# Graph layer and mixture of experts in one kernel: last messages unsplit in fp32, carry copies last, expert weights prepared in the round, tile list earlier

### What is the reference?

```python
def gnn(x, heads, tails, rel):                 # x is the layer-normed input
    h_self = x @ W_self.T + b_self
    H_all = jnp.einsum('rod,nd->rno', W_rel, x) + b_rel[:, None, :]    # 16 relations
    agg = segment_sum(H_all[rel, tails], heads) + segment_sum(H_all[rel + R, heads], tails)
    return relu(h_self + agg)

def ffn(x):                                    # x is the layer-normed result of the first
    router_logits = x @ router_w.T
    top_vals, top_idx = jax.lax.top_k(router_logits, 2)
    combine = ...                              # softmax of the two, zero elsewhere
    for wg, wu, wd, ce in experts:             # 16 of them, F = 1024
        out += ce[:, None] * ((silu(x @ wg) * (x @ wu)) @ wd)

x = x + gnn(layernorm(x)); x = x + ffn(layernorm(x))
```

### Which lines change?

Six things change together.

1. The last span's 15 blocks are no longer split: `last_message` multiplies a float32 one-hot (`last_hot`, made ahead on VectorE) with the gathered float32 rows in one matmul. The gathers that reuse a buffer of the last span wait for the matmul.
2. ScalarE's `carry_out` copies come after all five tiles' norms; `high2` copies `xn` instead of evaluating the norm twice; `new_tokens` and `token_lows` alternate.
3. In the round, half of the first expert's gate weights is split, and its up weights are loaded. For that, `stage_up`, `g_hi_sb` and `g_lo_sb` live in both stages, and the round's relation weights lie in their memory.
4. In the expert stage the order of loads changes (half of the second gate, then the first down weights), and ScalarE and VectorE skip the half that is done.
5. The product `p_slots` comes before the second expert's gate product instead of behind it, and its copies come before `up_high(1)`.
6. On VectorE `out_rows` and `list_groups` come before `body(1)` and `list_tiles` before `body(2)`, instead of each behind that body; the load that is far ahead (`ahead`) is issued later, in two parts.

```diff
-            w_nat = sb("w_nat", [P, 2, KC, D], F32, g)
-            wt_hi_sb = sb("wt_hi_sb", [P, 2, KC, D], F32R, g)
-            wt_lo_sb = sb("wt_lo_sb", [P, 2, KC, D], F32R, g)
+            w_nat, wt_hi_sb, wt_lo_sb = [a[:].rearrange("p c f -> p (c f)").rearrange("p (s c d) -> p s c d", s=2, c=KC)
+                                         for a in (stage_up, g_hi_sb, g_lo_sb)]
...
                     sp.dma_start(out[t * TP + MAIN:(t + 1) * TP], x2[MAIN:TP, t]).then_inc(x2_stored, 16)
+                    if t == 2:
+                        sp.wait_ge(w_low, KC * WEIGHTS)
+                        for i in range(2):
+                            sp.dma_start(stage_up[:, 2 * i:2 * i + 2], up_w[0][i]).then_inc(up_loaded, 16)
+                sp.wait_ge(up_loaded, 32)
...
                     if b >= ROWS:
-                        pool.wait_ge(part_lo, b - ROWS + 1)
+                        pool.wait_ge(part_lo if b - ROWS < last_span else block_done, b - ROWS + 1)
...
+                def gate_low(k):
+
+                    at = slice(k % 2 * D, k % 2 * D + D)
+                    dve.wait_ge(gate_hi, k + 1)
+                    v.tensor_tensor(g_lo_sb[:, k // 2, at], stage_gate[:, k // 2, at], g_hi_sb[:, k // 2, at].bitcast(F32), ALU.subtract)
...
-                for b in range(due(PRODUCTS), last_span):
+                left, lasts = range(due(PRODUCTS), last_span), BLOCKS - last_span
+                for k, b in enumerate(left):
                     message(b)
+                    if k < KC:
+                        gate_low(k)
+                    for n in range(lasts * k // len(left), lasts * (k + 1) // len(left)):
+                        v.tensor_scalar(last_hot(last_span + n), seg_iota[:], seg_of[:, last_span + n:last_span + n + 1], None,
+                                        ALU.is_equal).then_inc(last_hot_ready, 1)
                 for t in range(T):
-                    for k in range(last_in_tile):
-                        message(last_span + t * last_in_tile + k)
+                    new_tokens(t)
                     if t:
-                        new_tokens(t - 1)
-                new_tokens(T - 1)
-                for t in range(T):
-                    token_lows(t)
+                        token_lows(t - 1)
+                token_lows(T - 1)
...
-                    s.activation(xn_hi[:, t], x2[:, t], ACT.Identity, bias=shift[:, t:t + 1], scale=rstd[:, t:t + 1]).then_inc(xn_hi_ready, 1)
+
+                def high2(t):
+                    act.wait_ge(ln2_ready, t + 1)
+                    s.copy(xn_hi[:, t], xn[:, t]).then_inc(xn_hi_ready, 1)
...
                 for t in range(T):
-                    for k in range(last_in_tile):
-                        message(last_span + t * last_in_tile + k)
+                    root(t)
+                    normal2(t)
                     if t:
-                        carry_out(t - 1)
-                        root(t - 1)
-                    if t > 1:
-                        x2_copy(t - 2)
-                    if t:
-                        normal2(t - 1)
-                carry_out(T - 1)
-                root(T - 1)
-                x2_copy(T - 2)
-                normal2(T - 1)
+                        x2_copy(t - 1)
+                    high2(t)
                 x2_copy(T - 1)
+                for t in range(T):
+                    carry_out(t)
...
+                def last_message(b):
+
+                    pe.wait_ge(last_hot_ready, b - last_span + 1)
+                    pe.wait_ge(gathered[b % ROWS], nth_round * (16 * BLOCKS // ROWS) + 16 * (b // ROWS + 1))
+                    m.matmul(p_sum[0:TP, tile_of[b]], last_hot(b), rows_sb[:, b % ROWS], start=False, skip_group_check=True,
+                             stop=((b - last_span + 1) % last_in_tile == 0)).then_inc(block_done, 1)
...
-                    load("u", 0, 0)
-                    load("u", 0, 1)
+                    load("g", 1, 0)
                     for part in (slice(0, MAIN), slice(MAIN, TP)):
                         sp.dma_start(token_rows[part], xn[part]).then_inc(ln2_stored, 16)
+                    load("d", 0, 0)
+                    load("d", 0, 1)
...
-                    reload("g", 1, 1)
+                    sp.wait_ge(split_lo["g"], 2)
+                    load("g", 1, 1)
+                    reload("u", 1, 1)
                     sp.wait_ge(shares_ready, 1)
                     sp.dma_start(share_dram[1:N + 1].rearrange("(t p) e -> p t e", p=TP), shares[:, 0]).then_inc(shares_stored, 16)
-                    load("d", 0, 0)
-                    load("d", 0, 1)
-                    reload("u", 1, 1)
...
-                    expert = listed(AHEAD)
                     sp.wait_ge(ln2_stored, 32)
-                    for i in range(2):
-                        sp.dma_start(ahead[i], w_piece("g", expert, i)).then_inc(ahead_loaded[i], 16)
-                    with sp.Fori(3, AHEAD - 2) as e:
+                    for e in range(3, AHEAD - 2):
                         next_tiles(e)
+                        if e < 5:
+                            sp.dma_start(ahead[e - 3], w_piece("g", listed(AHEAD), e - 3)).then_inc(ahead_loaded[e - 3], 16)
...
-                    low("g", 0, 0)
                     places()
                     x_low(0)
                     low("g", 0, 1)
...
                     low("u", 1, 1)
-                    body(1)
                     out_rows()
                     list_groups()
+                    body(1)
+                    list_tiles()
                     body(2)
-                    list_tiles()
...
-                    up_high(1)
                     act.wait_ge(slots_full, 1)
                     s.copy(rows_of_tokens[:], p_slots[:, 2:3]).then_inc(token_rows_ready, 1)
...
                     act.wait_ge(slots_ready, 1)
+                    up_high(1)
...
-                    pe.wait_ge(silu_ready, 2)
-                    pe.wait_ge(xt_lo_ready, 2)
-                    wide_product("g", 1, p_gate)
                     pe.wait_ge(places_ready, 1)
                     for c in range(2 * T):
                         i = m.matmul(p_slots, slot_hot[:, c], tag[:, c].rearrange("p j e -> p (j e)"), start=(c == 0), stop=(c == 2 * T - 1))
                     i.then_inc(slots_full, 1)
+                    pe.wait_ge(silu_ready, 2)
+                    pe.wait_ge(xt_lo_ready, 2)
+                    wide_product("g", 1, p_gate)
```

More of the change, by code:

```diff
@@ L97, in build @@
         stage_gate = sb("stage_gate", [P, KC, F], F32)
+        stage_up = sb("stage_up", [P, KC, F], F32)
+        g_hi_sb = sb("g_hi_sb", [P, KC, F], F32R)
+        g_lo_sb = sb("g_lo_sb", [P, KC, F], F32R)
         before = sb("before", [TP, TP], F16)
@@ L130, in build @@
         scale2_ready, xn_hi_ready = sem("scale2_ready"), sem("xn_hi_ready")
+        up_loaded, gate_hi, last_hot_ready = sem("up_loaded"), sem("gate_hi"), sem("last_hot_ready")
         x2_full, x2_copied, logits_full = sem("x2_full"), sem("x2_copied"), sem("logits_full")
         round_sems = range(steps.num, logits_full.num + 1)
-        assert len(round_sems) == 48 + OUTS
+        assert len(round_sems) == 51 + OUTS
         ln2_stored, gap_ready, exp_ready = sem("ln2_stored"), sem("gap_ready"), sem("exp_ready")
@@ L213, in build @@
             block_at = sb("block_at", [EP, 2, EC], F32, g)
-            lane_hot = sb("lane_hot", [EP, HOT_SETS, HOT, P], F16, g)
-            told_hot = sb("told_hot", [EP, HOT_SETS, HOT, 2 * max(IN_DIR)], F16, g)
+            lane_whole = sb("lane_whole", [P, HOT_SETS, HOT, P], F16, g)
+            told_whole = sb("told_whole", [P, HOT_SETS, HOT, 2 * max(IN_DIR)], F16, g)
+            lane_hot, told_hot = lane_whole[0:EP], told_whole[0:EP]
+            last_hots = [a[:].rearrange("p s k n -> p (s k n)").bitcast(F32) for a in (told_whole, lane_whole)]
             rel_of = sb("rel_of", [P, max(IN_DIR)], F32, g)
@@ L218, in build @@
             row_of = sb("row_of", [P, BLOCKS], I32, g)
-            h_sb = sb("h_sb", [TP, OUTS, D], F32, g)
+            h_whole = sb("h_whole", [P, OUTS, D], F32, g)
+            h_sb = h_whole[0:TP]
             rows_sb = sb("rows_sb", [P, ROWS, D], F32, g)
@@ L227, in build @@
             seg_hot = sb("seg_hot", [P, HOTS, TP], F32R, g)
-            xt2 = w_nat[:, 1].rearrange("p c d -> p (c d)")[:, 0:2 * KC * TP].rearrange("p (b c n) -> p b c n", b=2, c=KC)
+            xt2 = h_whole[:].rearrange("p c d -> p (c d)")[:, 0:2 * KC * TP].rearrange("p (b c n) -> p b c n", b=2, c=KC)
             p_sum = ps("p_sum", [P, T, 512], F32, g)
@@ L248, in build, with last_hot @@
             last_in_tile = SPANS[-1][3]
+            lasts_in_told = HOT_SETS * HOT * max(IN_DIR) // TP
+            def last_hot(b):
+                k = b - last_span
+                a, k = (last_hots[0], k) if k < lasts_in_told else (last_hots[1], k - lasts_in_told)
+                return a[:, k * TP:(k + 1) * TP]
             first_of_tile = [t * SPANS[0][3] for t in range(T)]
@@ L462, in w_rest @@
```

(47 more changed lines are left out.)

### What does the profiler show before the change?

How to read it: one execution, slowest core, us unless ns; L and a number is a source line. 1 busy time by engine, 2 the same in 40 slices (tenths; PEclk the granted TensorE clock), 3 DMA queues, 4 the chain that set the end, 5 groups by cost and what they waited for, 6 DMA issues and landing times. The chain is left out here.

```text
span 778.0 us, 11172 instructions
## 1 busy us (share of the span) xinstructions
PE 716.4 (92%) x3282; PEld 566.2 (73%) x3282; DVE 635.2 (82%) x1298; ACT 461.9 (59%) x648; POOL 304.0 (39%) x279
## 2 busy tenths in 40 slices
PE   5999998999999999999965979589999999999993
PEld 4777776777777777777734758468888888888882
DVE  8898978997898676667667999769999999988980
ACT  3433255543455665565456667278887888778861
POOL 3000077714776777757730042123332222222201
PEclk9999999999999999999966999799999999999998
DMA  7247488856887889867652899979989999999932
GB/s 219 94 134 254 151 270 278 275 180 200 292 271 237 251 291 302 297 197 234 204 161 90 311 400 343 353 233 379 407 281 351 392 370 372 374 393 374 373 106 27
DMA packets 52128, 208.50 MB, mean 268 GB/s; under 512 B 9497, under 2 KB 9894, under 8 KB 36854
## 3 DMA queue, kind: packets, MB, share of 16 engines
q1 hardware_dynamic: 32694, 149.65, 51.5%
q0 software_dynamic: 19392, 58.35, 26.3%
HBM read 180.17 MB, written 27.80 MB: 267 GB/s over the span
## 5 line engine op out<-in xcount | busy, mean ns | idle before, releaser
L364 POOL DMA_INDIRECT rows_sb<-h_dram,row_of x190 | 208.7, 1098 | 181.3 <-DVE row_of L506 86.8
L516 DVE TENSOR_TENSOR rows_lo<-rows_sb,rows_hi 128x512 fp32r<-128x512 f32 x190 | 130.1, 685 | 63.0 <-ACT rows_hi L643 62.8
L637 ACT COPY h_sb<-p_h 125x512 f32<-125x512 f32 x80 | 46.9, 586 | 149.6 <-PE p_h L758 149.6
L770 PE MATMUL p_h<-wt_hi_sb,xt_hi_whole 128*125 128x512 f32 x320 | 128.9, 403 | 0.0
L643 ACT CAST rows_hi<-rows_sb 128x512 fp32r<-128x512 f32 x190 | 108.5, 621 | 33.2 <-DMA rows_sb<-h_dram,row_of 31.3
L771 PE MATMUL p_h<-wt_lo_sb,xt_hi_whole 128*125 128x512 f32 x320 | 127.3, 398 | 0.0
L772 PE MATMUL p_h<-wt_hi_sb,xt_lo_whole 128*125 128x512 f32 x320 | 127.1, 397 | 0.0
L1128 POOL DMA_INDIRECT tokens<-token_dram,rows_of_tokens x15 | 17.1, 1142 | 181.6 <-ACT rows_of_tokens L1388 122.9
L801 PE MATMUL p_sum<-rows_hi,seg_hot 128*125 128x512 f32 x190 | 80.5, 424 | 7.5 <-DVE rows_lo L516 7.2
L1172 DVE TENSOR_TENSOR d_lo_sb<-stage_down,d_hi_sb 128x2048 fp32r<-128x2048 f32 x32 | 71.9, 2287 | 14.5 <-ACT d_hi_sb L1373 14.5
L1172 DVE TENSOR_TENSOR u_lo_sb<-stage_up,u_hi_sb 128x2048 fp32r<-128x2048 f32 x34 | 76.5, 2288 | 3.8 <-ACT u_hi_sb L1373 2.5
(11 more groups left out here) (276 smaller groups left out, 1351.2 us busy)
## 6 DMA issues: line engine op xcount, KB each, us to landing
stage_up<-in_L_ffn_up_w SPq DMA_DIRECT2D x34, 1024.0 KB, 8.0
stage_gate<-in_L_ffn_gate_w SPq DMA_DIRECT2D x32, 1024.0 KB, 8.5
stage_down<-in_L_ffn_down_w SPq DMA_DIRECT2D x32, 1024.0 KB, 7.7
h_dram<-h_sb SPq DMA_DIRECT2D x80, 224.0 KB
w_nat<-in_L_gnn_W_rel SPq DMA_DIRECT2D x16, 1024.0 KB, 8.4
rows_sb<-h_dram,row_of POOLq DMA_INDIRECT x190, 4.9
h_dram<-h_sb SPq DMA_DIRECT2D x80, 26.0 KB
stage_gate<-in_L_ffn_down_w SPq DMA_DIRECT2D x2, 1024.0 KB, 9.2
```

The costliest lines, as they stand in the source:

```text
L364: q.indirect_dma_start(rows_sb[:, b % ROWS], None, h_dram[0:1 + made(n) * TP], bass.IndirectOffsetOnAxis(ap=row_of[:, b:b + 1].bitcast(U32 ...
L516: v.tensor_tensor(rows_lo[:, b % PARTS], rows_sb[:, b % ROWS], rows_hi[:, b % PARTS].bitcast(F32), ALU.subtract).then_inc(part_lo, 1)
L637: s.copy(h_sb[:, i % OUTS], p_h[0:TP, i % 2]).then_inc(h_taken, 1)
L770: m.matmul(o, xt_hi[:, dc, at], wt_hi_sb[:, j % 2, dc], start=(dc == 0), stop=False)
```

### How fast was the old version?

| what | value |
|---|---|
| median of 3 runs | 779.17 us (778.86 to 781.76) |
| the profiled execution | 779.79 us, span 778.0 us |
| mean granted clock of TensorE | 0.968 of full |
| TensorE (PE) busy | 716.4 us, 92% |
| VectorE (DVE) busy | 635.2 us, 82% |
| ScalarE (ACT) busy | 461.9 us, 59% |
| GpSimd (POOL) busy | 304.0 us, 39% |
| DMA | 208.50 MB, 268 GB/s over the span |

### What happened to the run time?

Faster: a run takes 2.5% less time than it did.

| | before | after |
|---|---|---|
| median | 779.01 us (778.55 to 781.76, 4 runs) | 759.92 us (758.21 to 760.91, 4 runs) |
| ratio | | 0.9745, 95% interval 0.9717 to 0.9774 |
| span of the profiled execution | 778.0 us | 758.2 us |
| VectorE busy | 635.2 us | 626.2 us |
| ScalarE busy | 461.9 us | 452.3 us |

A forecast was written before the change was run, and what follows sets the result against it. From about 387 us to the experts' start, waits rather than any engine's work bound the kernel; TensorE was fully busy behind the list wait. Gains 8 + 5 + 7 = 20, less 1 for transfers, 19 us: 760 us, range 751 to 769.

The forecast's parts named there:

- the end of the round: Last span of the graph layer: without splits TensorE takes rows as they land, round ends about 415 instead of 423, 8 us.
- the list of tiles: Expert stage: an earlier list removes most of TensorE's 8.9 us wait, costs 4.1 us of VectorE; 6 us plus 1 from clock.
- the start of the experts: Up to the third expert's gate product: up weights and slot product moved forward bring token rows sooner, 5 us gained.
- transfers: Deduction from the summed gains for transfers already at full share, 1 us.
- each float32 message: End of the round: a float32 matmul of 512 columns replaces a 0.47 us pair, allowed 0.47 to 0.93 us at full clock.
- the late carry copies: End of the round: ScalarE's five late copies, 0.58 us each, push its end to about 415, after logits near 412.
- the clock: Expert stage, with the earlier list of tiles: 1 us more gained from the clock, beside the 6 us.
- worst case: Float32 messages at half clock, 1.9 us each, hold the round to 428; transfers absorb the rest: 784 us; slower 0.04.

### Why was the prediction right?

The prediction gave 760 us, range 751 to 769, and 759.92 was measured. Two of its three places of gain were right, the end of the round and the list of tiles, and so was the total, but that it came within 0.1 us is luck: the terms were 8 us for the end of the round, 5 for the start of the experts and 7 for the list of tiles, less 1 for transfers, and in the profiles the lead of the changed kernel grew by 6.6, 1.1 and 12.1 us over these three stretches, with nothing taken off by transfers. The errors cancel.

**What made the kernel faster.** Two stops. First, VectorE worked out the list of tiles only after the third expert's inputs, and TensorE stood 8.9 us for it; when the list came, two loads of 1 MB went out together with an addition of output rows, which then took 9.7 us to land. Put back together, VectorE's old order with the late list and the early loads cost 12.0 us of the 19.1 (771.9 instead of 759.92): 8.0 for the order (767.92), 4.0 for the loads. Second, the splits of the last messages stood between the tiles' norms at the end of the graph layer; with the old end put back the kernel took 766.34 us, 6.4 more. That makes 18.4 of 19.1 us, by undoing one part at a time from the changed kernel. The 0.7 us that are left are within the spread of the runs; the weights prepared in the round and the moved slot product were not undone by themselves.

**The end of the round, forecast 8 us, measured 6.4.** The mechanism was right: without splits the tiles follow the gathers, each float32 message costs 0.86 us (forecast as 0.47 to 0.93, summed at 0.93), and the granted clock rose from 0.70 to 0.95 in this stretch, in which TensorE's busy share rose from 68% to 76% (26.47 of 39.2 us before, 24.82 of 32.6 after). The Trainium skill, page "FP8 and Floating Point Precision", section "TensorE Precision Notes", says that true float32 takes 4 passes through the array. The trace agrees roughly: 0.86 us is 3.7 times the 0.23 us that one fp32r matmul of 512 columns takes in it, and each message stands there as two records.

The forecast had TensorE busy with messages until about 406, the logits near 412 and the round's end at 415; the fifth tile's `x2` (the result of the graph layer) was begun at 408.15, the logits copied at 414.85 and the experts begun at 416.59. What it left out is a collision that the change itself makes: the up weights' 2 MB are issued at 398.80, one microsecond after the last gather (397.68). With that load moved behind the fifth tile the last gather landed in 5.3 us instead of 9.2, the fifth `x2` came at 405.20 and the logits at 411.96, as forecast. It gains nothing in the end (760.15 us), since the round then waits 6.7 us for the load. The forecast also charged 3 us for the late carry copies; with the copies back in their old place the time is the same (759.75 us).

**The start of the experts, forecast 5 us, about 1 measured.** This is the step that failed. It added up waits of TensorE (3.4 us for the tokens, 1.5 for the low half of the second gate) and took them for gain. They did go, but from the start of the experts to the second expert's turn (the transposition of its hidden values, one for each expert) TensorE took 48.5 us after the change and 49.6 before. VectorE sets the pace there. In the windows of this stretch (length, then busy PE, PEld, DVE, ACT, POOL, clock, DMA share, GB/s) it was idle for only 3.9 us before the change and for 4.4 after:

```profile
423.20:472.80 49.60, 40.20 (x182) 31.64 (x183) 45.68 (x83) 34.79 (x34) 11.57 (x6) 0.89 0.93 343
```

```profile
416.60:465.10 48.50, 40.94 (x182) 32.81 (x182) 44.09 (x101) 33.32 (x35) 11.57 (x6) 0.86 0.83 299
```

Of VectorE's own work only half a gate split left (2.3 us), while `out_rows` and `list_groups` (450.55 to 453.71) came ahead of the second expert; the forecast charged VectorE for the list, but not for these two. The other kernels show their price. First a kernel with the list late, in which GpSimd's first addition of output rows does not wait for it, and in which the two stand behind the second expert again, then the changed kernel with the carry copies back in their old place, in which they stand ahead of it:

```profile
415.90:461.20 45.30, 38.31 (x182) 30.78 (x182) 41.42 (x81) 32.58 (x33) 12.32 (x6) 0.92 0.88 313
```

```profile
414.60:462.30 47.70, 38.50 (x181) 30.73 (x181) 44.04 (x101) 33.28 (x35) 12.70 (x6) 0.92 0.87 306
```

At the same clock of 0.92 the two groups of small operations cost 2.4 us of time, for 2.6 us of work. Without them 4.3 us would have been gained, near the forecast. The last 0.8 us (48.5 instead of 47.7) stand beside a lower clock: in the changed kernel's profile the second gate product, behind a wait of 2.2 us for the slot product's tags, ran at 0.77 (443.2 to 450.5), with the carry copies back at 1.00 behind the same wait.

**The list of tiles, forecast 7 us, measured 12.0 with the far-ahead loads.** The forecast took most of the 8.9 us wait, charged 4.1 us of VectorE's work, and left 6, though 8.9 less 4.1 is 4.8; it added 1 us for the clock. Two things were missed. The clock gave more: with the list late again, the expert behind the stop took 20.4 us instead of 18.1 with TensorE busy throughout, at a granted clock of 0.88: 2.3 us. And VectorE's wait of 9.8 us for the split down weights, one expert later, was not priced at all. GpSimd's addition of rows, held until the list was there, was not to blame by itself, as a kernel that issues it before the list is there took 767.75 us where 767.92 were taken with it held. With the two 1 MB loads issued beside the addition it took 11.6 us to land instead of 4.9, ScalarE waited 9.8 instead of 3.2, and the kernel lost 4.0 us. The 12.0 us are net: in the old order the second expert's turn comes some 2.4 us sooner, and the stop at the list takes that back (10.8 us instead of 8.9).

**Transfers.** The forecast took off 1 us for them, and its worst case let them absorb the gain. They did not: behind the fifth expert's turn both kernels run 18.1 us per expert, with TensorE busy all the time, so every microsecond gained ahead of it arrived at the end.

### What carries over to other kernels?

Price a stretch by the idle time of the engine that is busiest in it, not by the waits of the engine that comes last: here VectorE was busy 82.75 of the 100 us from the start of the experts to the fourth turn, so 17.25 us was the most that reordering could give, and 12.9 came. Charge every operation that is moved ahead, the small ones too: two groups of them, 2.6 us together, cost 2.4. Small values that steer a loop (lists, counts) belong in front of the large work of the engine that makes them, as several engines may stop for them at once; here TensorE stopped for 8.9 us and then paid a second time in clock. And keep large prefetches out of the moments in which a small gather or scatter is on the path: here 2 MB issued within a microsecond or so of one cost it 3.9 us of landing time (a gather) and 6.7 us (an addition).

### What did the runs show that was not expected?

- A stop of 10.8 us of TensorE was followed by 2.3 us lost at the lower clock (20.4 us at 0.88 for an expert that takes 18.1), and a wait of ScalarE of 3.2 us in the same stretch cost nothing: with it gone the kernel took 767.75 instead of 767.92 us.
- The landing of one small indirect transfer ranged from 3.6 to 9.2 us among the last fifteen gathers, the longest, that of the last, beside the 2 MB of up weights; without that neighbour the same gather took 5.3 us, and the longest of all was 6.1. An addition of rows took 4.9 us to land, and 11.6 us with two 1 MB loads issued beside it; the first two of the changed kernel took 10.7 us each, with weight loads around them, and no engine waited for them. The Trainium skill, page "DMA: Bandwidth & Descriptors", section "Queues, rings and completion order", says that each DMA engine takes turns between the queues and drains a packet of one before it switches; the longer landings agree with it, but no run here looked at single packets.
